# From chunk 36 on, a 5x5 convolution split by even and odd columns as well as rows, with the differences on VectorE

### What is the reference?

```python
x = x + _L0_conv_ref(_gn(x), L0_conv_alpha, L0_conv_w)
x = x + _L1_conv_ref(_gn(x), L1_conv_weight)   # 5x5, 32 to 32 channels, reflected borders

def _L1_conv_ref(x, weight):
    xp = jnp.pad(x, ((0, 0), (0, 0), (2, 2), (2, 2)), mode='reflect')
    # circular convolution of xp with weight by fft2, then
    return out[:, :, 2:-2, 2:-2]
```

### Which lines change?

From chunk 36 on (FAST) columns are split too: the even columns, and the differences of odd and even columns, with the weights of neighbouring taps summed (sum_weights), make each of the three row products into three of half width: 8 taps of 256 columns in place of 5 of 512. A part that both column halves share is computed once and added to both (fast_shared, and the second instruction of fast_rows). The differences of columns and of rows are made by VectorE (fast_columns) instead of GpSimd; the float16 parts of the third set of columns are made by ScalarE (fast_hi) and VectorE (fast_lo). GpSimd keeps the low part of the first two sets (chunk_lo). FW is 389 and HW is 130.

```diff
+    FAST = 36
+    HW, FW = WP // 2, 3 * (WP // 2) - 1
...
+        fastx = raw_flat[:, 0:12 * FW].rearrange("p (s k n) -> p s k n", s=2, k=6)
+        tap_sums = raw_flat[:, 12 * FW:12 * FW + 6 * P].rearrange("p (r s n) -> p r s n", r=3, s=2)
+        fast_odd = split[:, :, :, :, :, :, :].rearrange("p a t f c k w -> p (a t f c k w)")[:, 0:24 * (HW - 1)]\
+            .rearrange("p (s t k n) -> p s t k n", s=2, t=2, k=6)
+        shared = fold[:, :, 0].rearrange("p a c k w -> p a (c k w)")
...
             def chunk_differences(k):
+                if k >= FAST:
+                    return
...
             def chunk_lo(k):
                 pool.wait_ge(S["xc_hi"], k + 1)
-                G.tensor_tensor(conv_in[:, k % 2, 1], x1t[:, k % 2], conv_in[:, k % 2, 0], ALU.subtract).then_inc(S["xc_lo"], 1)
+                x = fastx[:, k % 2, :, 0:WP] if k >= FAST else x1t[:, k % 2]
+                G.tensor_tensor(conv_in[:, k % 2, 1], x, conv_in[:, k % 2, 0], ALU.subtract).then_inc(S["xc_lo"], 1)
...
             def normalise_x1(k):
+                if k >= FAST:
+                    return normalise_fast(k)
...
+            def normalise_fast(k):
+                b, buf = k // NCHUNK, x1t[:, k % 2]
+                act.wait_ge(S[f"xc_in{k % 2}"], loads(k, 2))
+                act.wait_ge(S["gn2_done"], b + 1)
+                act.wait_ge(S["fold_done"], NPAIRS - WIDE // 2)
+                wait(act, "fx_lo", k - FAST - 1)
+                A.activation(fastx[:, k % 2, 0:CB, 0:W // 2], buf[:, 0:CB, 1:1 + W:2], ACT.Identity,
+                             bias=gn2[:, b % 2, 12:13], scale=gn2[:, b % 2, 11:12])
+                A.activation(buf[:, 0:CB, 2:2 + W:2], buf[:, 0:CB, 2:2 + W:2], ACT.Identity,
+                             bias=gn2[:, b % 2, 12:13], scale=gn2[:, b % 2, 11:12]).then_inc(S["xc_n"], 1)
+            def fast_hi(k):
+                act.wait_ge(S["xc_dif"], k + 1)
+                act.wait_ge(S["s1_mm"], NCH)
+                wait(act, "cv_mm", 3 * k - 3)
+                A.copy(conv_in[:, k % 2, 0], fastx[:, k % 2, :, 0:WP])
+                A.copy(fast_odd[:, k % 2, 0], fastx[:, k % 2, :, WP:FW]).then_inc(S["xc_hi"], 1)
+            def shared_out(k):
+                b = k // NCHUNK
+                act.wait_ge(S["cv_mm"], 3 * k + 1)
+                wait(act, "cv_free", 2 * k - 2)
+                A.activation(shared[:, k % 2], psum[:, 6, :], ACT.Identity, bias=gn2[:, b % 2, 8:9], scale=gn2[:, b % 2, 9:10])\
+                    .then_inc(S["fx_mid"], 1)
...
             def chunk_hi(k):
+                if k >= FAST:
+                    return fast_hi(k)
...
             def rows_out(k, h):
+                if k >= FAST:
+                    return shared_out(k) if h == 0 else None
...
+            def fast_columns(k):
+                buf, f, n = x1t[:, k % 2, 0:CB], fastx[:, k % 2], k - FAST + 1
+                dve.wait_ge(S["xc_n"], k + 1)
+                V.tensor_copy(buf[:, :, 0:W + 3:W + 2], buf[:, :, 2:W - 1:W - 4])
+                V.tensor_copy(f[:, 0:CB, HW - 2:HW], f[:, 0:CB, HW - 3:0:4 - HW]).then_inc(S["fx_pad"], 1)
+                dve.wait_ge(S["fx_pad"], n)
+                V.tensor_tensor(f[:, 0:CB, HW:WP], buf[:, :, 0:WP:2], f[:, 0:CB, 0:HW], ALU.subtract)
+                V.tensor_tensor(f[:, 0:CB, WP:FW], buf[:, :, 2:WP:2], f[:, 0:CB, 0:HW - 1], ALU.subtract).then_inc(S["fx_col"], 1)
+                dve.wait_ge(S["fx_col"], n)
+                V.tensor_tensor(f[:, 5, :], f[:, 2, :], f[:, 3, :], ALU.subtract).then_inc(S["fx_extra"], 1)
+                V.tensor_tensor(f[:, 0, :], f[:, 0, :], f[:, 1, :], ALU.subtract)
+                dve.wait_ge(S["fx_extra"], n)
+                V.tensor_tensor(f[:, 2:5:2, :], f[:, 2:5:2, :], f[:, 1:4:2, :], ALU.subtract).then_inc(S["xc_dif"], 1)
+            def fast_lo(k):
+                dve.wait_ge(S["xc_hi"], k + 1)
+                V.tensor_tensor(fast_odd[:, k % 2, 1], fastx[:, k % 2, :, WP:FW], fast_odd[:, k % 2, 0], ALU.subtract)\
+                    .then_inc(S["fx_lo"], 1)
+            def fast_shared(k):
+                b, n = k // NCHUNK, k - FAST + 1
+                dve.wait_ge(S["fx_mid"], n)
+                both = shared[:, k % 2].rearrange("p (c n) -> p c n", c=2)
+                V.scalar_tensor_tensor(both, psum[:, 1:2, 0:W].to_broadcast([P, 2, W]), gn2[:, b % 2, 9:10], both,
+                                       ALU.mult, ALU.add).then_inc(S["fx_both"], 1)
+            def fast_rows(k, h):
+                b, n = k // NCHUNK, k - FAST + 1
+                dve.wait_ge(S["cv_mm"], 3 * k + 2 + h)
+                dve.wait_ge(S["fx_both"], n)
+                dve.wait_ge(S[f"cv_out{h}"], 32 * k)
+                to = outs[:, h].rearrange("p j (i c) -> p c j i", c=2)
+                own = psum[:, 5 + 2 * h, :].rearrange("p (c j i) -> p c j i", c=2, j=2)
+                half = psum[:, 2 + h:3 + h, 0:W].rearrange("p o (j i) -> p o j i", j=2).to_broadcast([P, 2, 2, W // 2])
+                V.scalar_tensor_tensor(to, own, gn2[:, b % 2, 9:10], shared[:, k % 2].rearrange("p (c j i) -> p c j i", c=2, j=2),
+                                       ALU.mult, ALU.add).then_inc(S["fx_side"], 1)
+                dve.wait_ge(S["fx_side"], 2 * n - 1 + h)
+                V.scalar_tensor_tensor(to, half, gn2[:, b % 2, 9:10], to, ALU.mult, ALU.add).then_inc(S["cv_free"], 1)
...
+            def sum_weights(b):
+                g, to = gn2[:, b % 2], conv_sums(b)
+                dve.wait_ge(S["fold_done"], NPAIRS - 4 - WIDE // 2)
+                wait(dve, "ang_done", NCH if b == B - 1 else 0)
+                wait(dve, "ws_ready", b - (B - 2))
+                V.tensor_tensor(tap_sums, convw_raw[:, :, 2:KT:2, :], convw_raw[:, :, 1:KT:2, :], ALU.add).then_inc(S["ws_sum"], 1)
+                dve.wait_ge(S["ws_sum"], b - (B - 3))
+                V.tensor_scalar(to[:, 0], tap_sums, g[:, 14:15], None, ALU.mult).then_inc(S["ws_hi"], 1)
+                dve.wait_ge(S["ws_hi"], b - (B - 3))
+                V.scalar_tensor_tensor(to[:, 1], tap_sums, g[:, 14:15], to[:, 0], ALU.mult, ALU.subtract).then_inc(S["ws_ready"], 1)
...
             def pad_x1(k):
+                if k >= FAST:
+                    return fast_columns(k)
...
             def add_middle(k):
+                if k >= FAST:
+                    return fast_rows(k, 1)
...
                 units = units_at(n)
+                if (chunk_at(n, 1) or 0) >= FAST:
+                    fast_lo(chunk_at(n, 1))
                 if chunk_at(n, 2) is not None:
                     pad_x1(chunk_at(n, 2))
...
                     add_mixed(units[1])
+                if (chunk_at(n, -1) or 0) >= FAST:
+                    fast_shared(chunk_at(n, -1))
+                    fast_rows(chunk_at(n, -1), 0)
...
                     factor2(stat2_at(n, 4))
+                    if stat2_at(n, 4) >= B - 2:
+                        sum_weights(stat2_at(n, 4))
                     weights(stat2_at(n, 4))
...
+            def fast_part(k, j):
+                b, f = k // NCHUNK, k - FAST
+                pe.wait_ge(S["fx_lo"], f + 1)
+                pe.wait_ge(S["ws_ready"], b - (B - 3))
+                if f == 0 and j == 0:
+                    pe.wait_ge(S["z_lo"], NCH)
+                    pe.wait_ge(S["y_free"], NCH)
+                parts = [(n, c) for n in (1, 0, 2) for c in range(3)]
+                for n, c in parts[:4] if j == 0 else parts[4:]:
+                    if n == 1:
+                        pe.wait_ge(S["cv_free"], 2 * k) if f == 0 else pe.wait_ge(S["fx_mid"], f)
+                        wait(pe, "fx_both", f)
+                    else:
+                        pe.wait_ge(S["cv_part"], 2 * FAST)
+                        pe.wait_ge(S["cv_free"], 2 * k - 1 + n // 2)
+                    x, taps = (
+                        (conv_in[:, k % 2, :, :, HW:WP], ((0, (4,)), (1, (2,)), (2, (0,)))),
+                        (fast_odd[:, k % 2], ((0, (3,)), (1, (1,)))),
+                        (conv_in[:, k % 2, :, :, 0:HW], ((0, (4, 3)), (1, (2, 1)), (2, (0,)))))[c]
+                    dst = psum[:, (2, 1, 3)[n], 0:W] if c == 2 else psum[:, 5 + n, W * c:W * c + W]
+                    blocks, r = (slice(0, 6, 5), slice(1, 4, 2), slice(2, 5, 2))[n], (0, 2, 1)[n]
+                    terms = [(sh, kx, xt, wt) for sh, kx in taps for xt, wt in ((0, 0), (1, 0), (0, 1))]
+                    for sh, kx, xt, wt in terms:
+                        w = convw[:, b % 2, wt, r, kx[0], :] if len(kx) == 1 else conv_sums(b)[:, wt, r, kx[0] // 4, :]
+                        ins = T.matmul(dst, w, x[:, xt, blocks, sh:sh + W // 2],
+                                       start=(sh, kx, xt, wt) == terms[0], stop=(sh, kx, xt, wt) == terms[-1])
+                    if c == 2:
+                        ins.then_inc(S["cv_mm"], 1)
...
                 pe.wait_ge(S["xc_lo"], k + 1)
+                if k >= FAST:
+                    return fast_part(k, j)
```

(12 more changed lines are left out.)

### Where does the old version spend its time?

The page is one execution under the profiler, slowest core; times in us unless marked ns, Lnnn a source line. Parts: engine busy times, 40 slices in busy tenths (PEclk is TensorE's granted clock), DMA queues, the critical chain, the costliest instruction groups (busy, mean ns, idle before and its releaser), DMA issues.

```text
span 1879.0 us, 25075 instructions
## 1 busy us (share of the span) xinstructions
PE 1700.5 (90%) x8352; PEld 865.6 (46%) x8352; DVE 1395.2 (74%) x2025; ACT 1297.7 (69%) x1768; POOL 1278.0 (68%) x992
## 2 busy tenths in 40 slices
PE   2989989888886699899999898999999999999998
PEld 1434434344443355455555455455555544444443
DVE  7677777888988999788789999687889854443111
ACT  1588888877766888777678888677778872224442
POOL 1477777776776777877777777777777784336653
PEclk8899999999998899999999999999999999999999
DMA  3122222377752235767753335667732349964332
GB/s 113 34 90 79 101 90 82 121 259 259 271 185 94 92 108 191 248 244 255 240 166 119 119 118 205 235 244 250 262 115 89 120 162 363 337 231 132 119 114 84
DMA packets 225488, 316.57 MB, mean 168 GB/s; under 512 B 17776, under 2 KB 159312, under 8 KB 225360
## 3 DMA queue, kind: packets, MB, share of 16 engines
q1 hardware_dynamic: 225360, 314.96, 49.1%
HBM read 179.77 MB, written 134.74 MB: 167 GB/s over the span
## 4 chain that ended last, share of the span: by engine, by line
PE 59%; DVE 21%; ACT 9%; issue 8%; POOL 2%; DMA 0%; ACTq 0%; SPq 0%; DVEq 0%
PE psum L977 27%; PE psum L922 12%; PE psum L933 10%; PE psum L956 8%; ACT L480 3%; DVE Z L708 2%; DVE pol L737 2%; DVE trf L714 2%; ACT Z L455 2%; DVE sq L726 2%; DVE fold L702 2%; DVE bst L552 2%; DVE fold L704 1%; ACT sq L469 1%; ACT trf L481 1%
## 5 line engine op out<-in xcount | busy, mean ns | idle before, releaser
L977 PE MATMUL psum<-conv_in,convw 128*128 128x512 f16 x2880 | 643.0, 380 | 7.9 <-DVE outs L760 5.5
L977 PEld LDWEIGHTS psum<-conv_in,convw 128*128 128x128 f16 x2880 | 277.9, 97 | 367.4 <-issue 35.9
L933 PE MATMUL psum<-Grow,split 128*128 128x512 f16 x1536 | 374.3, 396 | 47.6 <-DVE Z L708 40.0
L956 PE MATMUL psum<-Gcol,Z 128*128 128x254 f16 (+1 forms) x2208 | 277.5, 273 | 4.9 <-issue 4.9
L499 ACT ACTIVATE outs<-psum,gn 128x512 f32<-128x512 f32 x128 | 99.5, 777 | 257.7 <-PE psum L977 190.3
L922 PE MATMUL psum<-arena,mixw 128*128 128x512 f32 x512 | 246.6, 610 | 33.9 <-issue 33.8
L369 POOL TENSOR_TENSOR sq<-sq,pol 128x512 f32<-128x512 f32 x128 | 171.7, 1342 | 154.1 <-ACT sq L476 153.8
L933 PEld LDWEIGHTS psum<-Grow,split 128*128 128x128 f16 x1536 | 152.5, 103 | 239.4 <-issue 84.5
L350 POOL TENSOR_TENSOR conv_in<-x1t,conv_in 128x1560 f16<-128x1560 f32 x64 | 202.5, 3164 | 84.2 <-ACT conv_in L493 84.2
L469 ACT ACTIVATE sq<-trf 128x512 f32<-128x512 f32 x256 | 147.2, 623 | 152.6 <-DVE trf L721 99.7
L956 PEld LDWEIGHTS psum<-Gcol,Z 128*128 128x128 f16 x2208 | 214.8, 98 | 70.7 <-issue 38.7
(11 more groups left out here) (160 smaller groups left out, 2563.2 us busy)
## 6 DMA issues: line engine op xcount, KB each, us to landing
pol_dram<-pol SPq DMA_DIRECT2D x128, 512.0 KB, 2.9
arena<-pol_dram SPq DMA_DIRECT2D x128, 512.0 KB, 5.8
x1t<-x_dram SPq DMA_DIRECT2D x64, 640.0 KB, 4.8
raw<-x SPq DMA_DIRECT2D x64, 512.0 KB, 4.4
arena<-x SPq DMA_DIRECT2D x128, 256.0 KB, 5.5
x_dram<-arena SPq DMA_DIRECT2D x256, 128.0 KB, 2.8
out<-outs SPq DMA_DIRECT2D x256, 128.0 KB, 2.2
Zmid<-Z SPq DMA_DIRECT2D x184, 2.0 KB
```

The costliest lines, as they stand in the source:

```text
L933: ins = T.matmul(psum[:, f, :], split[:, k, xt, f, c, kb, :], Grow[:, gt, kb].rearrange("p i r -> p (i r)"), start=(kb, xt, gt) == terms[0 ...
L956: ins = T.matmul(dst, Z[:, m % 2, f, zt, ri, P * j:P * j + P], Gcol[:, gt, c0:c0 + 2 * w], start=(ri, zt, gt) == terms[0], stop=f == 1 and ...
L977: ins = T.matmul(psum[:, 5 + n, :], convw[:, b % 2, wt, (0, 2, 1)[n], kx, :], conv_in[:, k % 2, xt, blocks, 4 - kx:4 - kx + W], start=(kx, ...
```

### What were the times without the change?

| | before |
|---|---|
| time, median of 3 | 1881.48 us |
| profiled execution, its own time | 1880.94 us |
| its span | 1879.0 us |
| PE busy | 1700.5 us (90%) |
| DVE busy | 1395.2 us (74%) |
| ACT busy | 1297.7 us (69%) |
| POOL busy | 1278.0 us (68%) |
| convolution matmuls (L977), 2880 | 643.0 us busy |

### What was predicted before the run?

The prediction took a loop between engines in program order, not TensorE, to bound the chunks alone: +11 us there, -4 beside the mixing, +1 or 2 for weight sums, giving 1889 us, range 1862 to 1925.

### Faster or slower?

Run time went up by 0.93%.

| | before | after |
|---|---|---|
| time, median | 1881.16 us (4 runs) | 1898.65 us (4 runs, 1897.39 to 1900.26) |
| ratio to before | | 1.0093, 95% interval 1.0076 to 1.0111 |
| profiled execution, its own time | 1880.94 us | 1900.26 us |
| its span | 1879.0 us | 1898.5 us |

The account below looks back on a forecast made before the run.

Parts of the forecast that it names:

- TensorE's own work falls to 7.9 us per chunk: From chunk 36 on, 72 matmuls of 256 columns replace 45 of 512: 7.9 us per chunk, 1.8 us less.
- a loop through VectorE and ScalarE: In the 19 chunks alone, engines waiting in program order take 10.3 us per chunk, +0.6 us each, +11 us in all.
- A VectorE copy stands until GpSimd's instruction ends: In each chunk's loop, if fast_lo gets in first, fast_columns begins its copies only at 1.0 + 3.2 us.
- Beside the mixing some 15.9 us per chunk and 4 us won: In 9 chunks beside the last batch's mixing, VectorE needs near 15.9 us with waits, against 16.4 before: -4 us.
- The weight sums add 1 or 2.: The new summing of neighbouring taps' weights (sum_weights) was to add 1 or 2 us to the kernel's time.

### Why was the prediction too small, and right in direction partly by luck?

The main cause of the outcome is that VectorE, with all differences on it, closes a loop of 9.86 us per chunk where TensorE's new work takes 7.93, so that TensorE's saving is lost; and that what VectorE does once in this stretch, with little time to spare, now stops TensorE. These single delays come to some 24.6 us in the profiles (2.3, 9.1 and 13.2 below), and they make the kernel slower than before. With 2.1 us of the loop left out (the three row subtractions) a chunk alone fell from 9.86 to 7.93 us and the kernel from 1898.65 to 1857.48 us; with the last batch's weights left out instead it took 1891.67 us.

The prediction said 1889 us, slower by 7.5; the kernel became slower by 17.5. The time lay inside its range of 1862 to 1925. The direction was partly luck: the forecast was slower because of the loop, but the loop cost only some 2 us more than before. By the terms below, an estimate, the kernel would have become 7 or 8 us faster without the single delays, nearly all of which the forecast did not have.

- **TensorE's own work falls to 7.9 us per chunk.** Right: where nothing held TensorE up, 72 matmuls took 7.93 us.
- **It is not TensorE but a loop through VectorE and ScalarE that sets the pace of the chunks alone, in 10.3 us if VectorE's low part of the third set of columns (fast_lo) gets in ahead of GpSimd's (chunk_lo).** The mechanism was right, and VectorE did get in first. The term was mis-sized; its sum was 0.45 us too long: GpSimd was through 3.95 us after the signal and not 4.2, since it lost about 0.8 us to VectorE's 0.96; the differences took 3.6 us where 3.7 were forecast, and ScalarE's two parts 2.2 instead of 2.4. Measured 9.86 us, against 9.75 before: some 2 us in all where 11 were forecast. That the waits count was shown by letting ScalarE make the short high part first, with a signal of its own: 9.10 us per chunk and 1888.02 us, with the same work.
- **A VectorE copy stands until GpSimd's instruction ends.** Right, for 0.6 us per chunk: ten elements in 0.70 to 0.77 us, and 0.20 or less where GpSimd had finished. The Trainium skill, in "SBUF — State Buffer", section "Who interferes with whom", says that a VectorE instruction with two inputs from SBUF contends with a GpSimd instruction that reads SBUF for ports that the two share, under an exclusive lock. For such pairs the traces agree, to about 0.15 us: VectorE's low part of 774 elements took 0.96 us when it came 0.05 us ahead (GpSimd then 3.87 instead of 3.02), and when GpSimd had begun 0.7 us ahead it took 3.14 us, to 0.8 us after GpSimd's end.
- **Beside the mixing some 15.9 us per chunk and 4 us won.** Right on the average, but not by one pace of VectorE: from the first to the last group of mixing matmuls lie 7.5 chunks, 118.8 us or 15.84 each, and 5.9 us are won. The first four chunks took TensorE's own 14.81 us each, and the other three and a half 17.0: there VectorE waited up to 3.4 us for output stores to free its buffers (the DMA share was 1.00 from 1600 to 1650 us), and TensorE for VectorE. With the row subtractions left out VectorE still waited up to 4.1 us for stores there, and rounds took up to 16.9 us.
- **"The weight sums add 1 or 2."** This step failed. It was the only term for what happens once, and single delays came to over 20 us. Across batch 2's sums the lag grew by 2.3 us. The changeover at chunk 36 cost 9.1: the first new differences stood ahead of the last old output additions in VectorE's program, and TensorE waited 2.6 and 5.3 us for banks. With that order turned round the kernel took 1896.39 us, 2.3 less by the medians (the two intervals overlap) and 4.8 by the profiles, so the order is a part of it at most. And around the last batch's statistics and weights two rounds took 13.1 and 19.8 us instead of 9.86. With the weights left out the kernel took 1891.67 us and TensorE's longest wait there fell from 8.9 to 2.9 us; the round of 13.1 us was not tested. The old table instructions had cost TensorE no wait before, since VectorE was busy for only 1.7 us per chunk; the forecast priced new work alone, and not the old work that lost its cover. Against all this the end of the kernel gave back 4.5 us.

The terms as measured, 2.3 + 9.1 - 5.9 + 11.8 = 17.3 us, make up the result; another 2.2 us, by which the profile after lags ahead of all new work, are left out. In the last of them are the 2 us of the steady chunks, the two long rounds (13.2 us) and the 4.5 us given back; those add up to 10.7, and 1.1 us is left unassigned.

### What carries over to other kernels?

When work moves from the engine that sets the pace to one with time to spare, add up the loop in which the receiving engine stands, in program order with its waits on others, and compare that with the new time of the first engine. Then list what the receiving engine does only once in that stretch (tables, statistics, a changeover of forms): where it has little time left to spare, it may no longer cover them. The one that was tested here, the last batch's weights, was paid at its full length: 6.1 us of instructions, 6.0 of waiting. Before giving up such a change, look for waits in the loop that an order of two instructions takes away: here that gave 10.6 us, and leaving out 2.1 us of work per chunk gave 41.

### What did the runs show of the hardware?

VectorE's waits for GpSimd do not look like waits in the profile: they lengthen the instruction. In the alone stretch VectorE is shown 89% busy (44.55 of 50 us), and 0.5 to 0.6 us of each chunk of that is one tiny copy.

TensorE's granted clock fell after some of its waits. Stretches of after, the columns as before: the first matmuls after the 8.9 us wait, the ones behind them, and a stretch of chunks alone with a wait of 1.7 to 1.8 us in each.

```profile
1733.00:1736.00 3.00, 2.97 (x15) 2.07 (x16) 2.17 (x3) 3.00 (x4) 2.21 (x1) 0.50 0.25 87
1737.00:1743.00 6.00, 5.75 (x53) 4.80 (x52) 5.67 (x9) 1.64 (x2) 0.66 (x1) 1.00 0.50 154
1784.00:1794.00 10.00, 8.29 (x76) 7.03 (x74) 8.91 (x15) 4.86 (x6) 3.98 (x2) 1.00 0.41 122
```

0.50 is the lower of its two levels, 1.2 GHz, and 1.00 the upper, 2.4 GHz. At the lower one nine matmuls took 2.08 us instead of 1.15. The same 2.08 us stood behind the waits of 5.29 and 3.36 us at the changeover (3.36 with the old additions first); behind the wait of 2.90 us, in the kernel without the last weights, nine took 1.15. The length of the last wait alone does not decide: in the kernel after the clock was 0.50 from 1702.9 to 1705.6 us too, behind a wait of 2.12 us (six matmuls took 1.44 us), and in the kernel without the last weights it was 1.00 behind a wait of the same 2.12 us (six took 0.83). So a wait can cost more than its length (behind the 8.9 us, 0.9 in the first nine matmuls and 0.7 in the six behind them: 1.48 us instead of 0.82), and the short ones in every chunk did not.
